# Tree attention: the third chunk's softmax sums in one span of twelve steps

## The diff under test

The span length is set for each query chunk: 4, 8, 12 and 8 steps in place of 8 for all. The first chunk has only 4 steps and the second 8, so their spans are as before, and the fourth keeps two of 8. The third chunk's spans of 8 and 4 become one of 12. `key_order` gives the third chunk the same order of key tiles for 12 as for 8 (0, 1, 9, 2, 10, 3, 4, 11, 5, 6, 8, 7). An item then has 5 spans, not 6, and 35 additions, not 34. As 5 is odd, the two `sums` buffers are picked by a count that runs on across items.

```diff
-    SPAN = 8
-    STEPS = [(qc, kt) for qc in range(QC) for kt in key_order(qc, SPAN)]
-    SPANS = [(qc, k, min(SPAN, NT * (qc + 1) - SPAN * k)) for qc in range(QC)
-             for k in range((NT * (qc + 1) + SPAN - 1) // SPAN)]
+    SPAN = [4, 8, 12, 8]
+    STEPS = [(qc, kt) for qc in range(QC) for kt in key_order(qc, SPAN[qc])]
+    SPANS = [(qc, k, min(SPAN[qc], NT * (qc + 1) - SPAN[qc] * k)) for qc in range(QC)
+             for k in range((NT * (qc + 1) + SPAN[qc] - 1) // SPAN[qc])]
...
+        def sums_of(j, g):
+            return sums[(j * len(SPANS) + g) % 2]
...
-                    tile = sums[(len(SPANS) - 1) % 2] if summed else probs[n % RING]
+                    tile = sums_of(ITEMS - 1, len(SPANS) - 1) if summed else probs[n % RING]
...
-                                            sums[g % 2][:, h, :], start=(k == 0), stop=(start_of(g + 1) > last_of(qc)))
+                                            sums_of(j, g)[:, h, :], start=(k == 0), stop=(start_of(g + 1) > last_of(qc)))
...
-                into, tile = sums[g % 2], probs[n % RING]
+                into, tile = sums_of(j, g), probs[n % RING]
```

## What the kernel has to compute

```python
agree = pq * pk + (1.0 - pq) * (1.0 - pk)
sim = jnp.cumprod(agree, axis=-1).sum(axis=-1) / Dt
sim = jnp.where(causal_mask[None, None], -jnp.inf, sim)
attn = jax.nn.softmax(sim, axis=-1)
V = (x @ Wv).reshape(Bc, Tc, H, dh).transpose(0, 2, 1, 3)
ctx = jnp.einsum('bhqk,bhkd->bhqd', attn, V)
```

## The kernel as it stood

| | before |
|---|---|
| time, median of 3 | 1607.88 us (1606.19 to 1609.06) |
| the profiled execution's own time | 1614.54 us |
| its span in the trace | 1612.7 us |
| VectorE's first and last sum start at | 156.3 and 718.7 us |
| busy in 450 to 500 us: PE, DVE, ACT | 49.45, 47.91, 47.58 us of 50 |
| granted TensorE clock there | 1.00 of full speed |

### One profiled run, no edit

The page is one execution under the profiler, slowest core; times in us unless marked ns, Lnnn a source line. Parts: engine busy times, 40 slices in busy tenths (PEclk is TensorE's granted clock), DMA queues, the critical chain, the costliest instruction groups (busy, mean ns, idle before and its releaser), DMA issues. The chain is left out here.

```text
span 1612.7 us, 37646 instructions
## 1 busy us (share of the span) xinstructions
PE 1533.4 (95%) x15688; PEld 794.8 (49%) x15688; DVE 1323.5 (82%) x1485; ACT 947.6 (59%) x1107; POOL 262.1 (16%) x277
## 2 busy tenths in 40 slices
PE   7999899999999999997999999999998899999997
PEld 5776444444444444443555555555555344444442
DVE  3666889999999999993778787687775699999995
ACT  1113899999999999981444544454533355444442
POOL 0000000000000000001222223122231033334444
PEclk9999999999999999999999999989998999999999
DMA  7999852616334461505534425446200355444443
GB/s 233 239 257 207 219 120 56 141 38 139 75 89 113 109 140 46 132 15 166 155 84 145 133 92 172 103 112 179 80 1 4 99 108 117 111 117 117 117 109 74
DMA packets 253096, 192.19 MB, mean 119 GB/s; under 512 B 134416, under 2 KB 211088, under 8 KB 252944
## 3 DMA queue, kind: packets, MB, share of 16 engines
q1 hardware_dynamic: 238160, 182.65, 45.0%
q10 hardware_dynamic: 14784, 7.34, 1.6%
HBM read 118.11 MB, written 42.47 MB: 100 GB/s over the span
## 5 line engine op out<-in xcount | busy, mean ns | idle before, releaser
L754 ACT ACTIVATE probs<-psum 128x1024 f32<-128x1024 f32 (+1 forms) x576 | 520.0, 1011 | 41.5 <-PE psum L666 19.3
L796 DVE TENSOR_TENSOR sums<-sums,probs 128x2048 f32<-128x2048 f32 (+2 forms) x221 | 407.6, 1845 | 20.8 <-DVE sums L796 1.9
L666 PE MATMUL psum<-queryT,keyT 128*32 128x512 f16 (+3 forms) x5120 | 334.9, 348 | 9.4 <-ACT probs L754 4.7
L682 PE MATMUL psum<-probs,value 128*32 128x512 f32 (+3 forms) x2560 | 296.3, 531 | 6.5 <-ACT numer L759 5.6
L666 PEld LDWEIGHTS psum<-queryT,keyT 128*32 128x32 f16 x5120 | 148.4, 96 | 229.1 <-issue 101.4
L1535 PE MATMUL psum<-ternaryT,xqT 128*128 128x512 bf16 x1024 | 228.9, 382 | 7.1 <-ACTq L42 4.2
L1568 ACT ACTIVATE hid<-psum,undo 128x512 f32<-128x512 f32 x128 | 87.4, 685 | 160.1 <-PE psum L1535 160.1
L1535 PEld LDWEIGHTS psum<-ternaryT,xqT 128*128 128x128 bf16 x1024 | 100.6, 99 | 130.9 <-SPq L1519 5.0
L1249 POOL TENSOR_TENSOR rstd<-moments,eps 128x4 f32<-128x4 f32 x15 | 3.0, 201 | 838.5 <-DVE moments L1346 838.5
L316 PE MATMUL psum<-w_vz,xT 128*128 128x296 f32 x512 | 130.6, 419 | 8.4 <-PEq L164 8.4
L1131 PE MATMUL psum<-xw_o,cT 128*128 128x512 f32 x256 | 124.5, 632 | 5.4 <-ACT cT L1231 5.4
(11 more groups left out here) (120 smaller groups left out, 1841.9 us busy)
## 6 DMA issues: line engine op xcount, KB each, us to landing
keyT<-feat_d SPq DMA_DIRECT2D x128, 128.0 KB, 3.1
queryT<-feat_d SPq DMA_DIRECT2D x64, 256.0 KB, 4.6
feat_d<-featT SPq DMA_DIRECT2D x8, 1024.0 KB, 5.6
value<-v_d SPq DMA_DIRECT2D x32, 256.0 KB, 5.9
ctxT_d<-numer SPq DMA_DIRECT2D x32, 256.0 KB
tree_ctxT<-ctxT_d SPq DMA_DIRECT2D x8, 1024.0 KB, 5.7
tree_inverse<-inverse_d SPq DMA_DIRECT2D x32, 256.0 KB, 8.1
x_in<-in_x SPq DMA_DIRECT2D x8, 1024.0 KB, 12.7
```

The costliest lines, as they stand in the source:

```text
L666: last = nc.tensor.matmul(to[k:k + 32, bank, at:at + CH - q0], keyT[:, kt // NT, h, keys:keys + 32], queryT[:, qc, h, q0:CH], start=True, ...
L682: last = nc.tensor.matmul(psum[32 * h:32 * h + 32, NUM, q0:CH], value[:, kt // NT, kt % NT, 32 * h:32 * h + 32], probs[n % RING][:, h, q0:CH],
L754: nc.scalar.activation(into, heads, ACT.Exp, scale=1.0 / DEPTH).then_inc(exped.sem, 1)
L796: nc.vector.tensor_tensor(into[:, :, q0:CH], other[:, :, q0:CH], tile[:, :, q0:CH], ALU.add)\
```

## On the chip

Slower: a run takes 1.2% more time than it did.

The changed kernel took 1630.19 us (median of 4 runs, 1624.72 to 1633.07), the kernel before 1608.47 us (median of 4, 1606.19 to 1614.39). The ratio is 1.0125, with a 95% interval of 1.0099 to 1.0150: slower by 20.1 us (15.9 to 24.1). (The ratio is formed over all runs; the two medians alone lie 21.7 us apart.) The profiled run of the changed kernel has a span of 1626.8 us, 14.1 us more than the 1612.7 us of before.

The account below looks back on a forecast made before the run. The prediction took VectorE to set the attention items' period: five steady items at 2.4 us (12.0 us), none for the first, 1.4 each for the third and last, together 14.8 us on 1607.9, giving 1622.7 us, range 1617 to 1628 us.

Parts of the forecast that it names:

- VectorE sets the pace: Attention stage: VectorE sets an item's period, 70.2 us, so TensorE's saving of 0.53 us per item lies off the path.
- The sign of the pacing engine: Attention stage: ScalarE stops for a sum once per item (1.35 and 0.94 us); VectorE stops for ScalarE only 0.42 us.
- no slack takes up the new sum in steady items: VectorE between second-chunk starts: it adds without a real pause, so five steady items pay 2.4 us each, 12.0 us.
- VectorE's wait of 5.74 us behind the first item's third chunk: First item: VectorE's wait for ScalarE right behind the third chunk hides the extra sum, so this item pays nothing.
- the size of the extra sum: VectorE, third chunk: one full-tile sum more, 2.29 us, or 2.34 to 2.40 us with the gap behind a dependent sum.
- The slack of 1 us: Third item: its successor starts with a 1.41 us wait against 0.42, so it hides about 1 us and pays 1.4.
- The 1.4 us for the last item: Last item of the attention: it leaves its last three steps to TensorE, and its added time is estimated at 1.4 us.
- The sum for the stage: Whole attention stage: the items' added times come together to 14.8 us, put on a baseline of 1607.9 us.
- The strongest way to the other side: Attention stage: TensorE paces, the sum fits VectorE's gaps; 4.2 us less, 1603.7 us; chance 0.03 for faster by over 0.2%.

## Afterwards

### Why the prediction was right on the cause and low on the size

The main cause of the measured slowdown is one more full-tile sum per item on VectorE, the engine that sets the items' period. The period of an undisturbed item grew by 2.60 us, from 70.17 to 72.77 us, and the attention stage ended 16.1 us later, while the stages behind it took 884.2 us in place of 886.1. Cutting only that sum from 2.29 to 0.23 us, with the longer span kept, took 2.07 us of the 2.60 back. Making one sum twice in the kernel before, with nothing else changed, gave +2.34 us per item and 1625.5 us, where the kernel before had 1611.5 in runs taken beside these.

- That VectorE sets the pace was right. TensorE was busy for 98.6% of the time from 240 to 720 us, but leaving out one denominator product per item, which is 0.53 us of it, left the mean period at 70.52 us against 70.55, and the time at 1608.5 us beside 1611.5 (ratio 0.9969 to 1.0011). The sign of the pacing engine was that VectorE stopped for ScalarE for only 0.42 us in an undisturbed item, while ScalarE stopped for VectorE's sums at the end of most items. The page "Perfetto Trace Analysis" of the Trainium skill, section "Identifying the Most-Contended Engine", says that a matmul busy share is no good measure of how near TensorE is to its limit; this case agrees in so far as 0.53 us per item could go at a share of 98.6% without a shorter time.
- That no slack takes up the new sum in steady items, and that VectorE's wait of 5.74 us behind the first item's third chunk hides it there, was right: the first item paid nothing (-0.14 us), and the wait shrank from 5.74 to 3.19 us.
- The step that failed inside the stage is the size of the extra sum, forecast at 2.4 us for each of five steady items. It cost 2.49 to 2.61 us. The forecast priced one chained sum at 2.29 us plus a gap of 0.10 us, and missed that the second short span's first sum, which waited for no other sum and started 0.09 us ahead of the end of the one before it, turned into a chained one that starts 0.10 us behind it. With the extra sum cut to 0.23 us this difference of 0.19 us is left over: an item then took 0.52 us more than before, where the sum and its gap are 0.33. The five steady items paid 12.8 us, not 12.0.
- The two items that were forecast at 1.4 us each, one with 1 us of slack and the last one, paid 1.61 and 1.83 us. The slack of 1 us was read rightly: VectorE's wait behind that item went from 1.41 to 0.42 us, and 2.60 less 0.99 is the 1.61. The 1.4 us for the last item was a guess with no row behind it, and near by luck: there the wait ahead of the last denominator copy went from 3.35 to 2.58 us, and 2.60 less 0.77 is the 1.83. The sum for the stage was 14.8 us and came out at 16.1.
- The stage is the smaller part of the miss in time. The forecast of 1622.7 us, with a range up to 1628, lay 7.5 us below the first measurement of 1630.2 us. The stage's terms are 1.3 us of this, and the baseline, 1608.5 us with its fourth run in place of 1607.9, is 0.6 us. The other 5.6 us lie between the medians' difference of 21.7 us and the stage's 16.1. The forecast put nothing outside the stage and took a median of three runs as its baseline, and its upper side of 5.3 us left too little room for either. Single runs of one kernel lie up to 16 us apart (1603.4 to 1619.1 us in 23 runs of before), along with a granted clock of 0.980 to 0.988. Six further runs of the changed kernel have a median of 1626.6 us, 23 of before 1611.5. Of the first difference of 20.1 us by the ratio, the attention stage explains 16. The rest lies within the interval (15.9 to 24.1 us) and can be scatter of that kind; whether the change itself lowers the clock a little, which would be worth 2 to 4 us, is open.
- The strongest way to the other side, TensorE as the pacer with 4.2 us to gain, did not occur: with that one denominator product left out, and no sum added, the mean period stayed the same within 0.03 us.

### What to carry to other kernels

To trade work between two engines that both look full, look for the one that hardly ever waits, and price the trade on that one alone: here 0.53 us of the other engine bought nothing, and 2.59 us of this one cost 2.60 us. When a reduction tree is cut into fewer, longer chains, each start that goes away adds one operation, and can also turn an operation that waited for nothing on its own engine into one that waits for its forerunner. Before a range is given, ask how far single runs of the kernel lie apart; the three runs of the baseline had a median 3.6 us below that of 23 later ones.

### What the runs showed of the hardware

- In these traces an addition on VectorE that reads the result of the one right before it, and waits for it, starts 0.10 us behind that one's end, and one that waits for no sum starts 0.09 us ahead of it: 0.19 us per link. An addition that waits for the one before it, but does not read its result, started 0.03 us behind its end in the kernel that makes one sum twice. The page "VectorE: DVE Perf Modes" of the Trainium skill, section "The DRAIN you can't avoid", reports that a semaphore after each of eight copies cost nothing against one after the last. Here every addition raises a semaphore, the early ones too, and the 0.19 us go with the wait for the operation just before; for additions chained in this way the rows differ from the page's result, and the measurement decides.
- An addition of 128x2048 f32 took 2.29 us and one of 128x64 took 226 ns. The same page's section "The TRN2 errata — SBUF-src ops pay a fixed extra latency per instruction" gives (N + 151) / 0.96 ns for an f32 addition of two tensors, measured at 512 and 2048 elements: 2291 ns for the full sum, with which the trace agrees. By the same formula 64 elements are an estimate of 224 ns; the trace has 226.
- A chained sum sometimes starts 0.46 us behind its forerunner and not 0.10, three times between 240 and 715 us of the changed kernel's trace (298.2, 413.0 and 648.5 us) and three times in the kernel before (300.6, 414.4 and 646.1 us), so these pauses cancel in the comparison. Timeline of VectorE, changed kernel:

```profile
412.96 10.28 DVE L799 TENSOR_TENSOR sums<-sums,probs 128x512 f32<-128x512 f32 x5 [0.46 <-DVE sums L799]
```

 The item that holds this pause is 73.12 us long, the next one 72.77 us; the 0.35 us between the two lengths go with this pause. Its cause is not known.
